# A fused attention and expert kernel: 39 blocks for 40, an attention step with its x1/x2 work reordered, first loads moved to SyncE, ranking passes spread over eight slots

**Profile.** One profiled execution on the slowest core, in us unless ns is written; L12 is line 12 of the kernel. 1 busy time (PEld: TensorE's weight loads), 2 busy tenths in 40 slices (PEclk: granted clock), 3 DMA queues, 4 the chain that ended last, 5 costly groups with the idle time before them and its releaser, 6 DMA issues.

```text
span 620.2 us, 18308 instructions
## 1 busy us (share of the span) xinstructions
PE 479.8 (77%) x5739; PEld 395.5 (64%) x5770; DVE 470.4 (76%) x1417; ACT 400.7 (65%) x767; POOL 336.6 (54%) x486
## 2 busy tenths in 40 slices
PE   6587978787887878867777656668499999999960
PEld 4476766676766757655666555544268888888840
DVE  5388899998898999888977986675566666666644
ACT  3386867676675777545666553447569888888840
POOL 3135345534543553525878777743131888888842
PEclk9698989998898999878988997777789999999995
DMA  4666455347355445716256311561133444534149
GB/s 144 129 153 128 82 102 116 89 89 145 83 100 105 104 95 90 145 32 119 78 96 143 106 32 30 155 167 42 36 104 50 94 93 89 93 70 92 46 126 283
DMA packets 165166, 63.17 MB, mean 102 GB/s; under 512 B 115011, under 2 KB 157783, under 8 KB 165092
## 3 DMA queue, kind: packets, MB, share of 16 engines
q1 hardware_dynamic: 157792, 53.22, 40.0%
q0 software_dynamic: 4640, 8.48, 4.6%
q10 hardware_dynamic: 2660, 0.53, 0.5%
HBM read 28.40 MB, written 25.38 MB: 87 GB/s over the span
## 4 chain that ended last, share of the span: by engine, by line
PE 36%; DVE 22%; issue 16%; POOL 11%; ACT 4%; DMA 3%; SPq 3%; ACTq 1%; DVEq 1%; POOLq 0%
PE bank L1367 9%; PE bank L1380 8%; DVE p_lo L358 3%; DVE O_tok L929 3%; PE bank L1212 3%; POOL listed L548 2%; POOL results L632 2%; DVE m_bf L944 2%; POOL rstd L537 2%; PE bank L1344 2%; DVE st L836 2%; PE bank L1302 2%; PE bank L1307 2%; PE bank L1203 2%; ACT V_hi L755 1%
## 5 line engine op out<-in xcount | busy, mean ns | idle before, releaser
L707 ACT ACTIVATE p<-bank 128x512 f32<-128x512 f32 x128 | 76.3, 596 | 56.9 <-PE bank L1307 23.5
L1033 DVE TENSOR_TENSOR h_lo<-h,h_hi 128x512 f16<-128x512 f32 x112 | 77.4, 692 | 44.6 <-ACT h_hi L772 43.6
L944 DVE TENSOR_REDUCE m_bf<-bank 128x4 bf16<-128x512 f32 x128 | 87.1, 681 | 16.1 <-PE bank L1325 15.4
L1380 PE MATMUL bank<-W_hi,h_hi 128*128 (+1 forms) x448 | 83.6, 222 | 13.3 <-DVE h_lo L1033 13.3
L632 POOL DMA_INDIRECT results<-y_sb,row_info x80 | 79.2, 990 | 19.5 <-issue 17.7
L548 POOL DMA_INDIRECT listed<-rows_of,row_no x64 | 65.0, 1016 | 39.8 <-DVE row_no L917 23.8
L358 POOL TENSOR_TENSOR p_lo<-p,p_hi 128x512 f16<-128x512 f32 x48 | 56.6, 1180 | 53.7 <-ACT p_hi L712 53.5
L712 ACT ACTIVATE p_hi<-p 128x512 f16<-128x512 f32 x128 | 80.6, 630 | 5.5
L1380 PE MATMUL bank<-W_lo,h_hi 128*128 (+1 forms) x448 | 83.0, 223 | 0.0
L1380 PE MATMUL bank<-W_hi,h_lo 128*128 (+1 forms) x448 | 83.0, 222 | 0.0
L769 ACT ACTIVATE h<-bank 128x512 f32<-128x512 f32 x112 | 66.9, 597 | 24.9 <-PE bank L1367 19.9
(11 more groups left out here) (207 smaller groups left out, 1361.8 us busy)
## 6 DMA issues: line engine op xcount, KB each, us to landing
k_rows<-k_parts SPq DMA_DIRECT2D x32, 256.0 KB, 3.0
Ks<-k_rows SPq DMA_DIRECT2D x64, 128.0 KB
w_in<-in_L_ffn_experts_w SPq DMA_DIRECT2D x16, 256.0 KB, 3.5
yt<-results SPq DMA_DIRECT2D x16, 256.0 KB, 5.2
ctx_in<-in_ctx SPq DMA_DIRECT2D x15, 256.0 KB
Qs<-q_rows SPq DMA_DIRECT2D x60, 64.0 KB
x_all<-in_x SPq DMA_DIRECT2D x16, 128.0 KB, 3.1
q_rows<-q_parts SPq DMA_DIRECT2D x16, 128.0 KB
```

What stands on the lines that cost most here:

```text
L707: act.activation(p32[:, s % 2, :], T_ps[s % 2][:, :], ACT.Exp, scale=XSCALE).then_inc(exp_done, 1)
L944: dve.tensor_reduce(m_bf[:, slot, :], M_ps[s % 2][:, :].rearrange("p (n k) -> p n k", k=SK), AX.X, ALU.max).then_inc(max_done, 1)
L1033: dve.tensor_tensor(h_lo[k % RING][:, :], h32[k % RING][:, :], h_hi[k % RING][:, :], ALU.subtract).then_inc(hlo_done, 1)
L1380: last = pe.matmul(y[:, t * D:t * D + D], hh[k % RING][:, cols], ww[:, w(c)], start=(first and c == 0 and t == 0 and m == 0), stop=(end an ...
```

**Timings so far.**

- time, median of 3: 619.81 us (618.86 to 620.81)
- profiled execution: its own time, its span: 621.95 us, 620.2 us
- busy share PE, DVE, ACT, POOL: 77%, 76%, 65%, 54%
- granted TensorE clock, mean: 0.906
- chain that ended last, by engine: PE 36%, DVE 22%, issue 16%, POOL 11%, ACT 4%
- busy us in 150 to 180 us (attention): PE 24.36, DVE 27.09, ACT 21.55, POOL 12.11
- busy us in 360 to 372 us (end of attention): PE 5.96, DVE 11.45, ACT 6.66, POOL 7.90
- busy us in 500 to 550 us (blocks): PE 48.32, DVE 33.40, ACT 41.68, POOL 41.09
- busy us in 600 to 610 us (end): PE 2.88, DVE 5.30, ACT 0, POOL 3.95

**Computes.**

```python
x = x + layernorm_affine(cross_attention(layernorm(x), ctx))   # 16 heads of width 8, 128 keys
x = x + causal_attention(layernorm(x))                         # one head of width 128, over 64 tokens
x = x + ffn(layernorm(x))
# ffn: a shared expert (128 -> 512 -> 128, silu) for every token, plus the top 2 of 8 experts
#      of the same shape, chosen by logits x @ gate_w.T, mixed by a softmax of the two logits
```

**Change tried.**

- 39 blocks, in five groups of 8, 8, 8, 8, 7, where there were 40.
- Slot 6 of VectorE: the two instructions of x2's sum stand before the normalisation of x1, which they followed.
- GpSimd computes x1b (x1 plus a bias) in slot 7, after the normalisation of x1 is done; it did so in slot 5, right after the root of x1's variance.
- The first half step's stacked queries are loaded by SyncE after the keys; ScalarE did it, within its prologue.
- The ranking pass takes slots 0 to 7, was 0 to 5: the index search of its tiles is cut into thirds over slots 1 to 3, the rank products move from slot 4 and PSUM bank 6 to slot 6 and bank 7. Rows of one part are sent in slot 7 instead of 6.

```diff
-BLOCKS = -(-((2 * T + E * (BR - 1)) // BR) // 8) * 8
+BLOCKS = (2 * T + E * (BR - 1)) // BR
 LB = 8
+GROUPS = -(-BLOCKS // LB)
+LAST_LB = BLOCKS - (GROUPS - 1) * LB
...
-        ("k", 4, 2, 0), ("rank", 4, 0, 0), ("pT", 4, -2, 1),
+        ("k", 4, 2, 0), ("pT", 4, -2, 1),
         ("v", 5, 1, 1), ("z", 5, -2, 0),
+        ("rank", 6, 0, 1),
         ("x1T", 7, -1, 1)]
...
-        R_ps = X_ps[0]
+        R_ps = X_ps[1]
...
-                if h > 0:
-                    if h < 2:
-                        sp.wait_ge(zeroed, h + 1)
-                    sp.wait_ge(q_written, 48 * h + 48)
-                    stack_queries(sp, r, stacked)
+                if h < 2:
+                    sp.wait_ge(zeroed, h + 1)
+                sp.wait_ge(q_written, 48 * h + 48)
+                stack_queries(sp, r)
...
                     if s == 5 and valid(h - 1):
                         root("x1", h - 1)
-                        pool.wait_ge(x1_done, h)
+                    if s == 0 and valid(h - 3):
+                        root("x2", h - 3)
+                    if s == 7 and valid(h - 1):
+
+                        pool.wait_ge(normed["x1"], (h - 1) * 2 + 2)
                         pool.tensor_tensor(x1b[1 - r][:, :, :], x1[1 - r][:, :, :],
                                            bcast[:, 1:2, :].broadcast_to([P, 2, D]), ALU.add).then_inc(x1b_done, 1)
-                    if s == 0 and valid(h - 3):
-                        root("x2", h - 3)
...
-                act.wait_ge(zeroed, 1)
-                act.wait_ge(q_written, 48)
-                stack_queries(act, 0, first_queries)
...
-                    for t in range(t0, t1):
+                if 1 <= stage <= 3:
+                    for t in range(t0 + (stage - 1) * nt // 3, t0 + stage * nt // 3):
                         dve.max_index(idx[:, t, :], top[:, t, :], lg[:, t, :]).then_inc(top_done, 1)
+                if stage == 3:
...
-                    if s == 6 and valid(b):
-                        need(dve, mm["x1T"], b)
-                        normalise("x1", b, x1[1 - r], x1n)
                     if s == 3 and valid(d):
...
                             last.then_inc(x2_done, 1)
+                    if s == 6 and valid(b):
+                        need(dve, mm["x1T"], b)
+                        normalise("x1", b, x1[1 - r], x1n)
...
-                    if beside(h) is not None and s < 6:
+                    if beside(h) is not None:
                         route(beside(h), s)
...
-            with pool.Fori(1, BLOCKS // LB) as i:
-                scatter(i)
+            with pool.Fori(1, GROUPS - 1) as i:
+                scatter(i, LB)
+            scatter(GROUPS - 1, LAST_LB)
```

More of the change, by code:

```diff
@@ L83 @@
 LOOPED = 10
-SENT = {HALVES - 5: (0, 0, 0, 0, 0, 0, 2, 0), HALVES - 4: (1, 2, 0, 2, 0, 0, 2, 1), HALVES - 3: (1, 2, 0, 2, 0, 0, 2, 1),
-        HALVES - 2: (1, 2, 0, 2, 0, 0, 2, 1), HALVES - 1: (1, 2, 0, 2, 0, 0, 1, 0), HALVES: (2, 2, 2, 1, 1, 1, 3, 1), HALVES + 1: (1, 1, 1, 0, 0, 0, 2, 1),
+SENT = {HALVES - 5: (0, 0, 0, 0, 0, 0, 0, 2), HALVES - 4: (1, 2, 0, 2, 0, 0, 2, 1), HALVES - 3: (1, 2, 0, 2, 0, 0, 2, 1),
+        HALVES - 2: (1, 2, 0, 2, 0, 0, 2, 1), HALVES - 1: (1, 2, 0, 2, 0, 0, 1, 0), HALVES: (2, 2, 2, 1, 1, 1, 3, 1), HALVES + 1: (1, 1, 1, 0, 0, 0, 0, 3),
         HALVES + 2: (0, 5, 0, 0, 0, 0, 0, 0)}
@@ L277, in perceiver @@
         q_written, k_written, stacked = sem("q_written"), sem("k_written"), sem("stacked")
-        first_queries = sem("first_queries")
         zeroed = sem("zeroed")
@@ L376, in stack_keys, with stack_queries, shared_y @@
                 eng.dma_start(Ks[r][ROWS_B * b:ROWS_B * (b + 1), :, :], k_from[b]).then_inc(stacked, 16)
-        def stack_queries(eng, r, done):
+        def stack_queries(eng, r):
             q_from = q_rows[r].rearrange("h x i a (b q) -> b (x i a) h q", b=CB)
             for b in range(CB):
-                eng.dma_start(Qs[r][ROWS_B * b:ROWS_B * (b + 1), :, b, :], q_from[b]).then_inc(done, 16)
+                eng.dma_start(Qs[r][ROWS_B * b:ROWS_B * (b + 1), :, b, :], q_from[b]).then_inc(stacked, 16)
+        def shared_y(g):
+            return g % 2 if g < BEFORE else (g + BLOCKS) % 2
         def one(n):
@@ L484, in _, with fetch @@
             sp.wait_ge(listed_done, 16 * 2 * NT)
-            def fetch(i):
-                for b in range(LB):
+            def fetch(i, blocks):
+                for b in range(blocks):
                     need(sp, scattered[b % RING], i * (32 * LB // RING) + 32 * (b // RING - 1))
@@ L494, in fetch @@
                                  ).then_inc(loaded[b], 16)
-            for i in range(BLOCKS // LB):
-                fetch(i)
+            for i in range(GROUPS):
+                fetch(i, LB if i < GROUPS - 1 else LAST_LB)
             for r in range(RING):
-                sp.wait_ge(scattered[r], 32 * (BLOCKS // RING))
+                sp.wait_ge(scattered[r], 32 * len(range(r, BLOCKS, RING)))
             res = results.rearrange("(n t p) d -> p n t d", p=P, n=2)
@@ L623, in _, with scatter @@
                 send_next()
-            def scatter(i):
-                for b in range(LB):
+            def scatter(i, blocks):
+                for b in range(blocks):
                     pool.wait_ge(y_done, i * LB + BEFORE + b + 1)
@@ L635, in scatter @@
                                                 bounds_check=2 * T - 1, oob_is_err=False).then_inc(scattered[b % RING], 16)
-            scatter(0)
-            with pool.Fori(1, BLOCKS // LB) as i:
-                scatter(i)
+            scatter(0, LB)
+            with pool.Fori(1, GROUPS - 1) as i:
+                scatter(i, LB)
+            scatter(GROUPS - 1, LAST_LB)
             for g in range(0, FG, 2):
@@ L772, in unit, with routed @@
                 act.activation(h_hi[k % RING][:, :], h32[k % RING][:, :], ACT.Copy).then_inc(hhi_done, 1)
-            def routed(i, end):
-                for b in range(LB):
+            def routed(i, blocks):
+                for b in range(blocks):
                     for q in range(BU):
@@ L785, in _ @@
                 unit(n, n)
[L786 to L789, removed]
+            routed(0, LB)
+            with act.Fori(1, GROUPS - 1) as i:
+                routed(i, LB)
+            routed(GROUPS - 1, LAST_LB)
             for n in range(N1, NU):
@@ L874, in route @@
                     dve.tensor_tensor(gates[:, tiles, 0], top[:, tiles, 1], top[:, tiles, 0], ALU.subtract).then_inc(gate_step, 1)
-                    for t in range(t0, t1):
+                if 1 <= stage <= 3:
+                    for t in range(t0 + (stage - 1) * nt // 3, t0 + stage * nt // 3):
                         dve.max_index(idx[:, t, :], top[:, t, :], lg[:, t, :]).then_inc(top_done, 1)
+                if stage == 3:
                     dve.wait_ge(top_done, logs + 2 * nt)
                     dve.tensor_copy(idxf[:, tiles, :], idx[:, tiles, 0:2]).then_inc(gate_step, 1)
-                if stage == 2:
+                if stage == 4:
                     dve.wait_ge(gate_exp, part + 1)
@@ L886, in route @@
                     dve.tensor_tensor(gates[:, tiles, 1], gates[:, tiles, 0], second_exp[:, tiles], ALU.mult).then_inc(gate_step, 1)
-                if stage == 3:
+                if stage == 5:
                     dve.wait_ge(gate_step, base + 5)
@@ L901, in route @@
                                           ALU.add).then_inc(picked, 1)
-                if stage == 5:
+                if stage == 6:
                     dve.wait_ge(mm["rank"], part + 1)
@@ L908, in route @@
                         dve.tensor_copy(load[:, :], R_ps[0:1, NT * E:NT * E + E]).then_inc(table, 1)
+                if stage == 7:
                     dve.wait_ge(ev["rank"], part + 1)
@@ L1048, in shared_out @@
                 tiles = x_all[:, g * GT:g * GT + GT, :]
-                dve.scalar_tensor_tensor(tiles, Y_ps[g % 2][:, :].rearrange("p (t d) -> p t d", d=D), 1.0 / WSCALE, tiles,
+                dve.scalar_tensor_tensor(tiles, Y_ps[shared_y(g)][:, :].rearrange("p (t d) -> p t d", d=D), 1.0 / WSCALE, tiles,
                                          ALU.mult, ALU.add).then_inc(y_done, 1)
@@ L1063, in routed_in, with routed @@
                 dve.tensor_tensor(tiles, tiles, buf[:, 0, :, :], ALU.add).then_inc(routed_added, 1)
-            def routed(i, first, end):
-                for b in range(LB):
+            def routed(i, first, blocks):
+                for b in range(blocks):
                     for q in range(BU):
@@ L1083, in _ @@
             step(HALVES + 2, 0)
-            for stage in range(6):
+            for stage in range(8):
                 route(LAST, stage)
@@ L1121, in _ @@
             shared_before(EARLY * CH, N0)
[L1122 to L1125, removed]
+            routed(0, True, LB)
+            with dve.Fori(1, GROUPS - 1) as i:
+                routed(i, False, LB)
+            routed(GROUPS - 1, False, LAST_LB)
```

(22 more changed lines are left out.)

**Outcome.** Faster: a run takes 3.3% less time than it did.

| | before | changed |
|---|---|---|
| median of 10 runs | 620.6 us (618.76 to 624.81) | 600.57 us (598.0 to 603.36) |
| ratio | | 0.9672, 95% interval 0.9643 to 0.9701 |
| span of the profiled execution | 620.2 us | 598.9 us |

The account below looks back on a forecast made before the run. It took nearly full VectorE to bound the attention half, and TensorE and GpSimd block by block, ending through GpSimd's scatters, the expert half. 2.9 + 2.5 + 5 + 1.5 = 11.9 us off 619.8 gave 608 us, 8 in 10 between 601 and 615.

Parts of the forecast that it names:

- The missing block: Expert half, chain through GpSimd's scatters: neighbouring blocks' scatters stand 2.9 us apart, nothing behind the last changes; gain 2.9 us.
- The start: Kernel start: ScalarE's 4.7 us wait before evicting xnT goes, but queries land later behind the keys; gain 2.5 us.
- The order of x1 and x2: Slot 6: x2's sum (0.60 us) fills VectorE's wait on GpSimd; half kept, 0.3 us in 16 half steps, 5 us.
- the give-back in slot 7 that was named: Slot 7: x1b meets x's normalisation; at worst holds VectorE up 0.79 us in all 16 half steps (12.6 us).
- The ranking pass: Three passes: the 2.19 us index search, cut in three, hides partly in the chain; gain 1.5 us in all.
- the work stays: Ranking pass: cutting the search hides it only partly, as VectorE has little room and its work is not reduced.
- the rank products now stand right ahead of x1T in its bank, which costs something: Ranking pass, new place of the rank products: claimed as a loss, unsized, within the net 1.5 us gain.
- The sum: Whole kernel: the four gains add to 11.9 us, taking 619.8 us to 608 us.

**Why the prediction was right in direction and wrong in size.**

**Main cause of the measured outcome.** The ranking passes. With the whole pass put back as it was, the new kernel took 610.3 us instead of 600.6: 9.7 of the 20 us (6.7 where the old order of x1 and x2 was put back as well). With only the early stages put back (search, gates, choice of rows) and the rank products left in slot 6 and the other bank, it took 603.4 us, so 6.9 us come from the place of the products and of what follows them, the row numbers that VectorE reads off and the sending of rows. Slot, bank, row numbers and sending moved together; no run parts them. The traces show what stood in the old place. In slot 4 TensorE reached the products before VectorE had counted the rows of each tile, or before the product ahead of them in their bank (k) had been evicted, and the next product in that bank (z) waited until VectorE had read them: 13.4 us of TensorE waits in three passes, 4.3 in the changed kernel, and 1.0 with early stages and late products. These waits are no price list. The half step of the first pass and the one behind it, with 4.0 us of them, became 4.2 us shorter by the move; the stretch of the later two passes, with 9.4 us, only 1.1.

**The missing block: 2.9 us foreseen.** Right. The expert part is 3.1 us shorter, and scatters stand 2.9 us apart in both.

**The start: 2.5 us foreseen, of a 4.7 us wait of ScalarE.** Right. V_lo, a VectorE instruction that comes once in every half step, starts 2.8 us earlier in the first; in the traces of the other kernels with the new start it was 2.1 to 3.6 us. The wait did not go as a whole: 2.34 of 4.73 us stayed, on TensorE. With the start and the block alone the kernel took 615.4 us, against 621.5 for the one before: 6 us (4.7 to 9.1 by the interval of the ratio) for 5.4 foreseen.

**The order of x1 and x2: 5 us foreseen, as 0.3 us in each of 16 half steps.** The mechanism was right and the term incomplete. The ordinary half step did go from 20.9 to 20.6 us, with the pair that normalises x1 (x1n) down from 1.86 to 0.94 us and the one that normalises x (xn) up from 0.59 to 1.05, the give-back in slot 7 that was named. But with the old order alone put back the kernel took 608.7 us, 8.1 more than the changed one; on top of the old ranking pass the old order cost 5.1 us. The part not counted is TensorE's clock. With the old order TensorE waited 1.41 us for x1n in every half step, with the new one 1.01 to 1.17. In all three traces with the old order two of six half steps of the steady stretch ran at a granted clock of 0.85 to 0.92 and took 22.4 to 23.5 us; in the four with the new order there was one of 21.8 or 21.9 us or none. Over those six steps the old order took 129.2 us and the changed kernel 124.9: 4.3 us, where 0.3 us each make 1.8. The two long steps were in the profile before (23.4 us at a granted clock of 0.85, between steps of 20.9 us at 1.00) and were not looked at. That the longer wait brings the falls fits the traces, one execution of each kernel, but most steps with the wait of 1.41 us had no fall.

**The ranking pass: 1.5 us foreseen.** This is the step that failed: the pass was worth 9.7 us beside the new order and 6.7 beside the old one. The step reckoned with VectorE only: the search stands 2.19 us in the chain, "the work stays", and "the rank products now stand right ahead of x1T in its bank, which costs something". The sign of that last part was wrong. Standing ahead of x1T costs 2.1 us of TensorE waits, but the old place ahead of z had 5.4, and the wait in front of the products went from 8.0 to 2.2; moving the products and what follows them late, and nothing else, took the kernel with the old pass from 610.3 to 603.4 us. The half step of the first pass showed it before any run: it took 31.1 us for some 21 of its neighbours, with 5.6 us more VectorE work in it (25.26 for 19.63 us), and 1.8 us of TensorE waiting for k's eviction. The search was mis-sized too: with it in one piece the kernel took 603.55 us, 3.0 more. TensorE runs dry behind it, for 3.0 us in the kernel before and 1.3 in the changed one, where its product waits for VectorE's q_parts, and then works at the lower clock. These are stretches of the kernel before, around the end of its search at 267.1 us:

```profile
266.00:268.00 2.00, 0.02 (x1) 0.00 (x0) 1.93 (x20) 0.50 (x1) 0.00 (x0) 0.99 0.00 0
268.00:270.00 2.00, 0.97 (x5) 0.97 (x6) 1.93 (x8) 0.00 (x0) 0.00 (x0) 0.50 0.00 0
270.00:272.00 2.00, 2.00 (x15) 1.81 (x15) 1.66 (x6) 1.75 (x7) 0.00 (x0) 0.50 0.00 0
272.00:274.00 2.00, 2.00 (x17) 0.92 (x15) 1.90 (x11) 1.12 (x2) 0.98 (x2) 0.50 0.00 0
```

TensorE (first number behind the comma) did 0.02 us in the first stretch, then had a granted clock of 0.50 for 6 us. Over this half step the clock was 0.84 before and 0.93 after.

**The sum.** Foreseen 2.9 + 2.5 + 5 + 1.5 = 11.9 us. Measured about 3.1 + 2.8 from the traces, and 14.8 us for order and pass together (615.4 - 600.6), where 6.5 were foreseen. What both terms left out lies in what a wait of TensorE brings with it: the engine in front of it was looked at, not the next product in the same bank, nor the clock after the wait.

**What stays open.** How the order's gain divides between moving x1b and putting the sum first: with x1b alone put back, the median was 609.11 us, but one execution of five took 603.43, and that one was profiled. Which of slot, bank, row numbers and sending makes the 6.9 us of the rank products, and where the 3 us of the search lie. And why in some steps the clock falls after a wait of 1.41 us and in others it does not.

**What to carry to other kernels.**

When products of two pipelines share a PSUM bank in a fixed order, cost a product's place by three waits: for its input, for the eviction of the one ahead of it in the bank, and of the next one for its own eviction. Move it to the slot where the input is a slot or more old and the bank's last user is already read; here that was worth 6.9 us with no instruction saved. Take such waits as a sign and not as the gain: most of the gain came in the half steps of the first pass, where VectorE, nearly full, waited for TensorE in its turn. A long unbroken run of small instructions on the engine that feeds TensorE can cost more than the same run in pieces (3.0 us here), since TensorE stands idle and may come back at half clock: cut it, and look at the granted clock of the stretch behind each idle time before putting a price on it.

**What the runs showed of the hardware that was not expected.**

- A pair of VectorE tensor_scalar instructions (128x128, float32, in SBUF) that takes 0.59 us alone takes 1.86 us (1.80 to 1.87 over the steps) where two GpSimd tensor_tensor instructions run beside it in turn, 1.43 us where the first of them is nearly over, and 0.94 us where it starts in the middle of a single one; the pair of scalar_tensor_tensor that reads PSUM keeps its 0.60 us beside the same GpSimd work.
- TensorE's clock fell to 1.2 GHz in half steps with no TensorE wait over 1.42 us: in two of six steady half steps in each trace where the wait for x1n was 1.41 us, and in one or none where it was 1.01 to 1.17 us. One fall made a half step 1.0 to 1.6 us longer, two 2.5 us.
